# Band attention: longer transfers, selects for masks, and paired value steps

## The edit

The scratch takes the layout of the stacks, with the rows for the maximum filled from a constant, so that 26 partitions come in one transfer. The whole-stack memsets become pieces, some of them in the rotary stage. The maxima of 2 x 4 heads go in one transfer, ahead of the loads of keys and queries. The mask of the previous block is a second select on GpSimd, except in the second tile of a sequence. Values of two steps stand together, and the ring `pT` has 8 blocks.

```diff
-    for G in range(4):                       # load_queries; load_keys alike
-        for r, z in enumerate((0, 1, 0)):
-            sp.dma_start(qx[32 * G + 2 + 8 * r:32 * G + 10 + 8 * r, n % RING_Q, 4 * G:4 * G + 4, :],
-                         parts[z, 32 * G:32 * G + 32, n * CHUNK:(n + 1) * CHUNK].rearrange("(e d) n -> d e n", d=DH)
-                         ).then_inc(q_in[n % RING_Q], 16)
-        sp.dma_start(qx[32 * G:32 * G + 2, n % RING_Q, 4 * G:4 * G + 4, :], zeros...)
+        sp.dma_start(qx[32 * G:32 * G + ROWS, n % RING_Q, 4 * G:4 * G + 4, :],
+                     parts[0, 4 * G:4 * G + 4, :, n * CHUNK:(n + 1) * CHUNK].rearrange("e r n -> r e n")
+                     ).then_inc(q_in[n % RING_Q], 16)
...
@@ rope_qkv, gpsimd
+                    if t in clears:
+                        clear, n = clears[t]
+                        for e in (0, 1) if t % 2 == 0 else (2, 3):
+                            clear(n, e).then_inc(cleared, 1)
@@ rope_qkv, sync
-                    for r in range(2):
-                        sp.dma_start(parts[2 * r, :, tile(t)], hi[:, t % 2, r, :]).then_inc(written[t % 2], 16)
-                        sp.dma_start(parts[2 * r + 1, :, tile(t)], lo[:, t % 2, r, :]).then_inc(written[t % 2], 16)
-                    if t == 2:
+                    for r, places in enumerate((((0, hi), (1, lo), (2, hi)), ((0, hi), (1, hi), (2, lo)))):
+                        for place, part in places:
+                            sp.dma_start(parts[r, :, 2 + DH * place:2 + DH * (place + 1), tile(t)], part[:, t % 2, r, :]
+                                         ).then_inc(written[t % 2], 16)
+                    if t in loads:
...
@@ band_attention, sync
-                load_keys(sp, parts, kst, 1, k_in)
                 for t in range(-2, NQ):
-                    (loads of queries and keys, as below)
                     if 0 <= t + 1 < NQ:
...
-                        for z in range(2):
-                            for G in range(4):
-                                sp.dma_start(qx[32 * G + z:32 * G + z + 1, slot, 4 * G:4 * G + 4, c0:c0 + QT],
-                                             mT[HB * z + 4 * G:HB * z + 4 * G + 4, g % 2, :]).then_inc(m_in[g % 2], 16)
+                        for G in range(4):
+                            sp.dma_start(qx[32 * G:32 * G + 2, slot, 4 * G:4 * G + 4, c0:c0 + QT],
+                                         mT[8 * G:8 * G + 8, g % 2, :]).then_inc(m_in[g % 2], 16)
+                    if t == 0:
+                        load_keys(sp, parts, kst, 1, k_in)
+                    if t >= 2 and t % 2 == 0 and t // 2 + 2 < N_CHUNK:
+                        sp.wait_ge(t_done, last_block(t - 1, 3) + 1)
+                        load_queries(sp, parts, qx, t // 2 + 2, q_in)
+                    if t >= NI8 and t % NI8 == 0 and t // NI8 + 1 < NB:
+                        sp.wait_ge(t_done, last_block(t - 1, 3) + 1)
+                        load_keys(sp, parts, kst, t // NI8 + 1, k_in)
@@ band_attention, gpsimd
-                for g in range(NQ):
-                    for s in range(4):
-                        n = number[(g, s, 1)]
+                for n, (g, s, a) in enumerate(blocks):
+                    if selected(g, a):           # a == 1 or g % NI8 > 1
+                        side = 1 if a else -1
                         pool.wait_ge(exp_done, n + 1)
                         (affine_select, now with pattern [side, QT] and channel_multiplier -side)
@@ band_attention, tensor
-                    if a == 0:
+                    if by_mask:                  # not selected(g, a)
                         (mask matmul into p_t)
...
                         if s == 0 and 0 <= t - 1:
+                            values(t - 1, 2)
                             values(t - 1, 3)
...
-                        if s > 0 and 0 <= t < NQ:
-                            values(t, s - 1)
+                        if s == 2 and 0 <= t < NQ:
+                            values(t, 0)
+                            values(t, 1)
@@ caller
-                nc.gpsimd.memset(zeros[:, :], 0.0).then_inc(cleared, 1)
-                nc.gpsimd.memset(kst[:, :, :, :], 1.0).then_inc(cleared, 1)
-                nc.gpsimd.memset(qx[:, :, :, :], 0.0).then_inc(cleared, 1)
+                for e in range(4):
+                    clear_keys(0, e).then_inc(cleared, 1)       # memset of kst[:, 0, e, :]
+                for e in range(4):
+                    clear_queries(0, e).then_inc(cleared, 1)    # memset of qx[:, 0, 4e:4e+4, :]
+            clears = {t: [(clear_queries, 1), (clear_queries, 2), (clear_keys, 1)][t // 2] for t in range(6)}
+            loads: after tile 2 the keys of sequence 0 and queries 0; after tile 4 queries 1 and 2
```

More of the change, by code:

```diff
@@ L907, with load_queries, rope_qkv @@
 RING_Q = 3
+ROWS = 2 + 3 * DH
 MASKED = -1e30
 MASKED_R = -float(2 ** 100)
-def load_queries(sp, parts, zeros, qx, n, q_in):
+def load_queries(sp, parts, qx, n, q_in):
     for G in range(4):
-        for r, z in enumerate((0, 1, 0)):
-            sp.dma_start(qx[32 * G + 2 + 8 * r:32 * G + 10 + 8 * r, n % RING_Q, 4 * G:4 * G + 4, :],
-                         parts[z, 32 * G:32 * G + 32, n * CHUNK:(n + 1) * CHUNK].rearrange("(e d) n -> d e n", d=DH)
-                         ).then_inc(q_in[n % RING_Q], 16)
-        sp.dma_start(qx[32 * G:32 * G + 2, n % RING_Q, 4 * G:4 * G + 4, :],
-                     zeros[:, :].rearrange("z (e n) -> z e n", e=4)).then_inc(q_in[n % RING_Q], 16)
+        sp.dma_start(qx[32 * G:32 * G + ROWS, n % RING_Q, 4 * G:4 * G + 4, :],
+                     parts[0, 4 * G:4 * G + 4, :, n * CHUNK:(n + 1) * CHUNK].rearrange("e r n -> r e n")
+                     ).then_inc(q_in[n % RING_Q], 16)
 def load_keys(sp, parts, kst, b, k_in):
     for G in range(4):
[L926 to L932, removed]
+        sp.dma_start(kst[32 * G:32 * G + ROWS, b % 2, :, :],
+                     parts[1, 4 * G:4 * G + 4, :, b * L:(b + 1) * L].rearrange("e r n -> r e n")).then_inc(k_in[b % 2], 16)
+def rope_qkv(nc, tag, h, qkv_w, rope, qs, k_first, v, vgc, blk, parts, filled, loads, clears):
     NT = T // TILE
@@ L955, in rope_qkv @@
         g_done = m.sem("g_done")
+        cleared = m.sem("cleared")
         written = [m.sem(f"written{j}") for j in range(2)]
@@ L996, in _ @@
                         if t >= 2:
-                            act.wait_ge(written[t % 2], 64 * (t // 2))
+                            act.wait_ge(written[t % 2], 96 * (t // 2))
                             act.wait_ge(lo_done, 2 * (t - 2) + r + 1)
@@ L1008, in halves @@
                         if t >= 2:
-                            dve.wait_ge(written[t % 2], 64 * (t // 2))
+                            dve.wait_ge(written[t % 2], 96 * (t // 2))
                         lower(nc.vector, lo[:, t % 2, r, :], summed(t, r), hi[:, t % 2, r, :]).then_inc(lo_done, 1)
@@ L1043, in _, with band_attention @@
                     sp.wait_ge(lo_done, 2 * t + 2)
-                    for r in range(2):
-                        sp.dma_start(parts[2 * r, :, tile(t)], hi[:, t % 2, r, :]).then_inc(written[t % 2], 16)
-                        sp.dma_start(parts[2 * r + 1, :, tile(t)], lo[:, t % 2, r, :]).then_inc(written[t % 2], 16)
-                    if t == 2:
+                    for r, places in enumerate((((0, hi), (1, lo), (2, hi)), ((0, hi), (1, hi), (2, lo)))):
[3 more added lines that the diff above has]
+                    if t in loads:
+                        sp.wait_ge(filled, 32)
                         for j in range(2):
-                            sp.wait_ge(written[j], 64)
-                        load_first(sp)
+                            sp.wait_ge(written[j], 96)
+                        loads[t](sp, cleared)
                 for j in range(2):
-                    sp.wait_ge(written[j], 64 * (NT // 2))
-def band_attention(nc, tag, qs, k_first, v, vgc, blk, head_mask, cm, ident, qx, kst, parts, zeros, q_in, k_in, oT):
+                    sp.wait_ge(written[j], 96 * (NT // 2))
+def band_attention(nc, tag, qs, k_first, v, vgc, blk, head_mask, cm, ident, qx, kst, parts, q_in, k_in, oT):
     W2 = 2 * QT
-    RT, RP = 3, 6
+    RT, RP = 3, 8
     mask_s = cm[:, 0:2 * W2].rearrange("q (y n) -> q y n", y=2)
-    mask_t = cm[:, 2 * W2:2 * W2 + 2 * QT].rearrange("q (y n) -> q y n", y=2)
-    ones_pad = cm[:, 2 * W2 + 2 * QT:2 * W2 + 3 * QT].rearrange("q (e c) -> q e c", e=4)
+    mask_t = cm[:, 2 * W2:2 * W2 + QT]
+    ones_pad = cm[:, 2 * W2 + QT:2 * W2 + 2 * QT].rearrange("q (e c) -> q e c", e=4)
     with PhaseMemory(nc, tag) as m:
@@ L1072, in band_attention @@
         nmx = m.sb("nmx", [P, 2, HB])
-        m32 = m.sb("m32", [P, 2, 2, HB])
+        m32 = m.sb("m32", [P, 2, 4, 2, 4])
         mT = m.sb("mT", [2 * HB, 2, QT])
@@ L1083, in band_attention @@
         p_x = m.ps("p_x", [P, 512])
-        mask_r = m.sb("mask_r", [P, 3, QT])
+        mask_r = m.sb("mask_r", [P, 2, QT])
         mask_done = m.sem("mask_done")
```

(94 more changed lines are left out.)

## The computation

```python
qkv = (x @ qkv_w.T).reshape(B, S, 3, 16, 8).transpose(2, 0, 3, 1, 4)
q, k, v = qkv
q = q * cos + rotate_half(q) * sin
k = k * cos + rotate_half(k) * sin
mask = (same_block_of_32 | (i < 4) | (j < 4) | (abs(i - j) <= 128)) & (j <= i)
scores = where(mask, q @ k.T * 8 ** -0.5, lowest)
out = softmax(scores) @ v
out = merge_heads(out) @ out_w.T
```

## The kernel as it stood

| what | value |
|---|---|
| median of 3 runs | 2805.67 us (2803.05 to 2807.09) |
| profiled execution, its own time | 2794.42 us |
| span of its trace | 2792.3 us |
| PE, DVE, ACT, POOL busy in the span | 81%, 72%, 46%, 32% |
| rotary stage and band attention end | about 1070 us, about 1465 us |
| window 1092 to 1140 us (steady attention) | PE busy 46.50, DVE 39.64, POOL 11.42 of 48 us |
| window 1195 to 1212 us (after a boundary of sequences) | PE busy 9.51 of 17 us, granted clock 0.67 |
| memset of all of `qx` on POOL, at 968.63 us | 10.33 us |
| 128x512 select on POOL (L1163) | 634 ns, 128 times |
| turning the maxima in: issue of one `c_qx<-ba_mT` DMA | 573 ns, 256 times |

### Profiler output for the unedited kernel

The page is one execution under the profiler, slowest core; times in us unless marked ns, Lnnn a source line. Parts: engine busy times, 40 slices in busy tenths (PEclk is TensorE's granted clock), DMA queues, the critical chain, the costliest instruction groups (busy, mean ns, idle before and its releaser), DMA issues. The chain is left out here.

```text
span 2792.3 us, 44683 instructions
## 1 busy us (share of the span) xinstructions
PE 2259.8 (81%) x12108; PEld 1443.1 (52%) x12108; DVE 2020.6 (72%) x5078; ACT 1293.4 (46%) x2291; POOL 895.7 (32%) x631
## 2 busy tenths in 40 slices
PE   7968788779999866977994878888876788888877
PEld 3322222357777524655671656565632566565633
DVE  4658888678888756766765878787834878787844
ACT  4244453446666522433342635454544535354544
POOL 0069999310000232211220615253300516152500
PEclk9879999879999986998997999999998889999989
DMA  1023222122120123011001000000000000000000
GB/s 55 2 92 109 102 90 90 61 63 61 31 61 31 44 86 106 25 36 44 22 10 64 1 1 0 0 0 0 0 23 8 1 1 0 0 0 0 0 1 30
DMA packets 39481, 94.54 MB, mean 34 GB/s; under 512 B 5560, under 2 KB 14032, under 8 KB 38416
## 3 DMA queue, kind: packets, MB, share of 16 engines
q1 hardware_dynamic: 39312, 92.59, 10.3%
HBM read 80.64 MB, written 10.88 MB: 33 GB/s over the span
## 5 line engine op out<-in xcount | busy, mean ns | idle before, releaser
L572 DVE TENSOR_TENSOR_SCAN ms_st<-ms_ring,ms_inp 128x1024 f32<-128x1024 f32 x128 | 289.5, 2284 | 47.8 <-POOL ms_inp L539 35.9
L607 PE MATMUL ms_p_y<-ms_st,k_consts 128*128 128x512 f32 x512 | 258.9, 633 | 76.6 <-DVE ms_st L572 76.4
L539 POOL TENSOR_TENSOR ms_inp<-ms_w,ms_Bb 128x1024 f32<-128x1024 f32 x128 | 296.5, 2377 | 7.4 <-DVE ms_st L572 7.4
L1671 ACT ACTIVATE at_ss<-at_ms,at_nmx 128x128 f32<-128x128 f32 x512 | 169.1, 391 | 223.1 <-DVE at_nmx L1779 223.1
L1847 POOL TENSOR_TENSOR at_oT<-at_oT 128x512 f32<-128x512 f32 x128 | 164.7, 1286 | 335.5 <-DVE at_oT L1717 335.4
L1311 ACT ACTIVATE ba_pT<-ba_p_t 128x512 f32<-128x512 f32 x240 | 131.7, 595 | 234.5 <-PE ba_p_t L1195 234.5
L835 ACT ACTIVATE mo_hid<-mo_p_up,b_gw 128x512 f32<-128x512 f32 x256 | 169.3, 691 | 131.6 <-PE mo_p_up L82 130.8
L1833 POOL TENSOR_TENSOR at_lns<-at_q,d_dc 128x512 f32<-128x512 f32 x128 | 136.5, 1069 | 261.2 <-PE at_bank L1562 258.6
L82 PE MATMUL at_bank<-at_sh_hi,d_qk_w_hi 128*128 128x512 f32 x256 | 143.2, 559 | 94.4 <-DVE at_sh_lo L75 83.8
L1329 DVE CUSTOM_DVE_ANT_0 ba_dump<-ba_p_s,c_cm,ba_gmin 128x256 f32<-128x256 f32 x384 | 163.4, 480 | 77.1 <-PE ba_p_s L1178 74.4
L607 PEld LDWEIGHTS ms_p_y<-ms_st,k_consts 128*128 128x128 f32 x512 | 91.2, 195 | 243.7 <-DVE ms_st L572 170.8
(11 more groups left out here) (243 smaller groups left out, 5390.3 us busy)
## 6 DMA issues: line engine op xcount, KB each, us to landing
ms_Bb<-B_scratch SPq DMA_DIRECT2D x16, 2048.0 KB
mo_wb<-w_scratch SPq DMA_DIRECT2D x8, 2048.0 KB
c_kst<-qk_scratch SPq DMA_DIRECT2D x48, 128.0 KB
c_qx<-qk_scratch SPq DMA_DIRECT2D x192, 32.0 KB
bw_w_full<-in_W SPq DMA_DIRECT2D x2, 2048.0 KB
qk_scratch<-rq_hi SPq DMA_DIRECT2D x16, 256.0 KB
qk_scratch<-rq_lo SPq DMA_DIRECT2D x16, 256.0 KB
c_qx<-ba_mT SPq DMA_DIRECT2D x256, 2.0 KB
```

What stands on the lines that cost most here:

```text
L539: nc.gpsimd.tensor_tensor(inp[:, at % NI, :], w[:, c, :], Bb[:, q % 2, i, :], ALU.mult).then_inc(inp_done, 1)
L572: nc.vector.tensor_tensor_scan(st[:, at % NT, :], ring[place(b, k) % ND][:, :], inp[:, at % NI, :], 0.0, ALU.mult, ALU.add).then_inc(st_do ...
L607: last = nc.tensor.matmul(p_y[:, c, a, :], ident, st[:, at % NT, a * TILE:(a + 1) * TILE], start=False, stop=n == NS - 1)
L1671: nc.scalar.activation(pr[:, s, :], ms[:, s % 4, :], ACT.Exp, bias=nmx[:, s:s + 1], scale=-1.0).then_inc(exp_done, 1)
```

## Measured

Run time went down by 2.9%.

| | before | after |
|---|---|---|
| median | 2804.36 us (4 runs, 2794.18 to 2807.09) | 2720.66 us (4 runs, 2717.29 to 2722.39) |
| ratio, 95% interval | | 0.9707 (0.968 to 0.9733) |
| profiled execution, its own time; span | 2794.42; 2792.3 us | 2721.36; 2719.7 us |

What follows compares the result with a forecast made beforehand. Different things bound the stages: GpSimd's memset, SyncE's issues, the maxima's DMA queued behind keys, and TensorE, then VectorE, in steady tiles. 10 + 14 + 42 + 19 = 85 us gained, so 2720 us; range 2692 to 2752.

Steps and rivals of the forecast that it cites:

- The memset cut into pieces: Layer norm: GpSimd's 10.33 us memset, cut into pieces that end before VectorE begins, gives back about 10 us.
- The rotary stage: Rotary stage: ScalarE's 27.41 us wait behind SyncE's 60 loads shrinks, against larger writes and more memsets; net gain 14 us.
- The forecast's way to a slower kernel: Loads and extra writes saturate DMA queues, selects hold up value matmuls: about 2820 us; slower given 0.03.
- The maxima's wait: Attention: TensorE's 49.0 us wait, nearly all at three sequence boundaries; 2 to 4 us of each stays, gain 40 us.
- 2 at the start: Start of the attention: half the issues give 2 us more.
- The steady part: Full attention tiles: VectorE at about 9.4 us becomes the bound; 0.8 us gained in each of 24 tiles, some 19.
- Its price for TensorE: Steady attention: four masks at 0.23 us and four shape changes at 0.1 fewer make 1.4 to 1.5 us less a tile.

## Review

### Why the prediction was right

It forecast 2720 us, and 2720.66 were measured. The sign was right, and so was the main mechanism, row maxima that wait behind bulk loads. That the sum fitted within a microsecond is luck: its terms gave 85 us and the stages of the traces 67.5, with two terms far too large and one too small, and the rest of the 83.7 us between the medians comes from elsewhere, as told at the end of this section.

**The main cause of the outcome.** The attention gives 55.8 of the 67.5 us that the changed stages lost, and 53.7 of these come from the transfers: in the kernel before, the small DMA that brings a tile's row maxima stood in one queue behind loads of queries and keys. TensorE waited 1.5 to 2.5 us for it in tiles with a query load and 14.5 and 14.7 us at two sequence boundaries, whose tiles came out 16 us longer than after the change. Edits of a few lines show it. With the order of issue alone changed on the kernel before, the query tiles fell from 12.21 to 10.54 us, but the attention only from 396.5 to 376.9, because the 25 us tile moved one place on. With the order alone undone on the kernel after, the two boundaries cost 5.0 and 6.3 us. With the keys alone back in transfers of 2 and 8 partitions, each key load cost 10.2 to 10.6 us and the attention took 31.0 longer. So at the boundaries it takes both, the new order and the wide transfers; in the query tiles either is enough. And with the masks and the eight shape changes a tile put back on TensorE, everything else as after, the attention took 343.7 us for 340.7: 52.8 of the 55.8 us come without them.

**The memset cut into pieces, forecast 10 us.** Right: VectorE's multiply-add went from 10.78 to 0.55 us; the stage gained 8.8, since the fill of the scratch adds 1.7 in front. The Trainium skill, "GPSIMD Engine Reference", section "Specifications", says that GpSimd shares its SBUF interfaces with VectorE, with contention where VectorE uses two ports or two SBUF inputs. The trace shows such a contention: this operation began 0.17 us before the 10.33 us memset and ended 0.28 us behind it. Which of the two conditions it met isn't shown.

**The rotary stage, forecast 14 us net.** Mis-sized: 2.9 us measured. The forecast read ScalarE's 27.41 us wait behind SyncE's 60 issues rightly (its longest wait fell to 14.78), but it took too little off for the larger writes, which it named. The stage moves 15.6 MB for 11.4, with the DMA engines 70 to 90% busy but for one gap, and without a third of the writes it took 67.4 us for 74.4. Those 7 us leave some 4 of the missing 11 unexplained. The forecast's way to a slower kernel, writes that fill the DMA queues, was in part real here, and ate the gain without turning it.

**The maxima's wait, forecast 40 us, and 2 at the start.** The mechanism was right, and placing and size were wrong. The forecast put nearly all of TensorE's 49.0 us of waiting for the maxima at three boundaries; 29.2 us lay at two (the third loads no keys) and 19.8 in eleven tiles with a query load. It also kept 2 to 4 us of each boundary wait for the maxima of the step behind; none stayed. Measured: 32.3 us at the two, 3.7 at the third and 17.7 in the query tiles, 53.7 in all. The forecast named the queueing behind keys but not what ends it: at the boundaries the width of the key transfers weighs more (10.4 and 10.6 us) than the order (5.0 and 6.3). The start gained 3.7 us for the 2 forecast, but not from half the issues: with masks and shape changes put back and the transfers as after, 3.3 of the 3.7 were gone, and VectorE's casts of the masks there took 7.2 us, as in the kernel before, for 3.6 in the kernel after. What decides between the two lengths isn't shown; with the order undone they took 7.0 with the masks as after.

**The steady part, forecast 0.8 us in each of 24 tiles, 19 in all.** This step failed: full tiles took 10.55 us before and 10.58 after. The forecast held that VectorE at 9.4 us would become the bound. VectorE is busy 8.7 us a tile and did not; the pairing of the values took away what the masks gave. With the values in single steps and the selects kept, tiles took 9.86 us and the attention 322.7, 18.0 less than after by the traces, with TensorE busy throughout. The prediction counted the shape changes saved and did not ask how long VectorE can live on two banks of scores. Its price for TensorE was also too high: four masks at 0.23 us and four changes at 0.1 make 1.3 us and not 1.4 to 1.5, and four masks less gave 0.7 (10.54 to 9.86).

**The rest of the difference.** Between the 67.5 us of the stages and the 83.7 us of the medians lie 16.2. Of these 5.1 are work in the two traces that the change does not touch, ahead of the stages and behind them. The other 11.1 are the step from the traces to the medians, chiefly because the profiled execution of before was 10 us under its median; in which stage those 10 us would lie isn't known.

### What to carry to other kernels

A small transfer that an engine waits for shares its queue with the bulk loads: look at what stands ahead of it for every one of its issues, and see whether a new order removes the wait or passes it to the next step. Cut a bulk load into transfers whose partition count keeps many DMA engines at work, since that shortens the queue for all behind it. Grouping instructions of one shape on the producer saves its switches but can starve a consumer that has only two buffers, as here; measure one tile's length with and without.

### What the runs showed of the hardware

- The same key bytes moved at 92 to 119 GB/s with half of the DMA engines busy in transfers of 8 partitions, at 160 to 177 GB/s with 0.82 to 0.86 busy in transfers of 26.
- Eight issues of maxima transfers of one partition each took SyncE 4.9 us, four of two partitions 2.6: half the count halved the time.
- A select of 128x512 on GpSimd took 634 to 638 ns whether 128 or 224 of them ran beside VectorE; VectorE's score reductions kept their 0.40 us pace beside them. Its small casts of the maxima took between 0.16 and 0.54 us before and between 0.16 and 0.61 after.
- TensorE's granted clock fell to 0.50 in stalls of 4.0 us (order undone on the kernel after), 8.4 us (narrow keys) and 14.5 us (the kernel before), and stood at 1.00 in the steady tiles, at 95% busy after the change.
- Two casts of masks by VectorE beside GpSimd's memsets of 3.5 us each were both through in 3.6 us in the kernel after, and took 7.0 to 7.2 in the kernel before and in the one with the order undone.
